# Routing of the first L1 expert layer, issued inside the second dense L0 expert stage

**Profiler page.** How to read it: one execution, slowest core, us unless ns; L and a number is a source line. 1 busy time by engine, 2 the same in 40 slices (tenths; PEclk the granted TensorE clock), 3 DMA queues, 4 the chain that set the end, 5 groups by cost and what they waited for, 6 DMA issues and landing times.

```text
span 1176.7 us, 17000 instructions
## 1 busy us (share of the span) xinstructions
PE 985.9 (84%) x4796; PEld 786.1 (67%) x4796; DVE 813.2 (69%) x2536; ACT 649.1 (55%) x1287; POOL 644.5 (55%) x599
## 2 busy tenths in 40 slices
PE   4999999988889999997665499997289963999980
PEld 3888888866668888886444488776157753877760
DVE  6777787757777777776544477776389834777774
ACT  4666665677645555554110367666278712767663
POOL 1666666633336666665577266667116763566661
PEclk9999999999999999999555699999599956999995
DMA  9960000000000000000011676762311116676637
GB/s 327 412 279 1 0 0 0 1 1 0 2 1 1 1 0 0 0 0 1 28 49 54 214 251 235 245 228 83 114 36 34 47 42 218 214 249 235 241 104 227
DMA packets 44918, 122.79 MB, mean 104 GB/s; under 512 B 8240, under 2 KB 21168, under 8 KB 38960
## 3 DMA queue, kind: packets, MB, share of 16 engines
q1 hardware_dynamic: 34864, 101.24, 24.0%
q0 software_dynamic: 9984, 20.73, 5.6%
HBM read 31.25 MB, written 42.27 MB: 62 GB/s over the span
## 4 chain that ended last, share of the span: by engine, by line
PE 47%; POOL 18%; DVE 11%; issue 10%; DMA 10%; ACT 4%; DVEq 0%; POOLq 0%; SPq 0%; ACTq 0%
PE bank L807 12%; PE bank L803 11%; PE bank L804 11%; POOL slot_rows L497 10%; DMA y_rows<-ysb,to_row 7%; POOL y_rows L517 6%; PE bank L811 4%; PE bank L868 3%; DVE lo L1813 2%; POOL rstd L439 2%; PE bank L1054 1%; DVE work L1488 1%; DMA y_pairs<-y_rows 1%; PE bank L824 1%; DVE ysb L1782 1%
## 5 line engine op out<-in xcount | busy, mean ns | idle before, releaser
L464 POOL TENSOR_TENSOR lo<-work,hi 128x512 fp32r<-128x512 f32 (+1 forms) x176 | 227.4, 1292 | 171.3 <-ACT hi L603 171.2
L517 POOL DMA_INDIRECT y_rows<-ysb,to_row x184 | 194.1, 1055 | 144.6 <-DVE ysb L1782 92.2
L603 ACT ACTIVATE hi<-work 128x512 fp32r<-128x512 f32 (+1 forms) x176 | 111.0, 631 | 101.3 <-DVE work L1439 100.8
L1429 DVE TENSOR_TENSOR work<-work,bank 128x512 f32<-128x512 f32 (+1 forms) x176 | 120.4, 684 | 53.7 <-ACT work L609 47.3
L497 POOL DMA_INDIRECT slot_rows<-row,pos x128 | 125.2, 978 | 50.0 <-issue 35.7
L803 PE MATMUL bank<-xh,w_high 128*128 128x512 f32 (+1 forms) x352 | 141.2, 401 | 2.3 <-ACT work L609 1.6
L1813 DVE TENSOR_TENSOR lo<-work,hi 128x512 fp32r<-128x512 f32 x184 | 127.0, 693 | 17.7 <-ACT hi L678 14.3
L807 PE MATMUL bank<-xl,w_high 128*128 128x512 f32 (+1 forms) x352 | 139.1, 395 | 0.0
L804 PE MATMUL bank<-xh,w_low 128*128 128x512 f32 (+1 forms) x352 | 138.9, 395 | 0.0
L676 ACT ACTIVATE work<-bank,staged 128x512 f32<-128x512 f32 x184 | 129.6, 706 | 6.4 <-PE bank L807 6.1
L1439 DVE TENSOR_TENSOR work<-work,bank 128x512 f32<-128x512 f32 (+1 forms) x176 | 120.4, 684 | 12.8 <-DVE work L1429 2.1
(11 more groups left out here) (222 smaller groups left out, 2300.8 us busy)
## 6 DMA issues: line engine op xcount, KB each, us to landing
staged<-experts SPq DMA_DIRECT2D x46, 1028.0 KB, 5.0
slot_rows<-row SPq DMA_DIRECT2D x1, 19008.0 KB, 51.4
xg<-slot_rows SPq DMA_DIRECT2D x46, 264.0 KB, 3.9
y_pairs<-y_rows SPq DMA_DIRECT2D x16, 512.0 KB, 5.1
experts_raw<-w_all SPq DMA_DIRECT2D x2, 2048.0 KB, 14.1
y_rows<-ysb,to_row POOLq DMA_INDIRECT x184
w_raw<-w_all SPq DMA_DIRECT2D x4, 520.0 KB, 7.5
slot_rows<-row,pos POOLq DMA_INDIRECT x128, 2.3
```

Of the source, the lines that this page charges most:

```text
L464: nc.gpsimd.tensor_tensor(lo[0:M, n, :], work[0:M, 1, n, :], hi[0:M, n, :].bitcast(F32), ALU.subtract).then_inc(s_ul, 1)
L517: nc.gpsimd.indirect_dma_start(y_rows[:], bass.IndirectOffsetOnAxis(to_row[:, t % 4, b:b + 1], 0), ysb[:, t % 2, b, :], None).then_inc(m_s ...
L603: A(hi[0:M, n, :], work[0:M, 1, n, :], ACT.Copy).then_inc(s_uh, 1)
L1429: V.tensor_tensor(S, S, UP[(p + k) % 2][0:M, :], ALU.mult).then_inc(s_t, 1)
```

**Old kernel.**

| | before |
|---|---|
| median of 3 runs (lowest, highest) | 1183.1 us (1180.87, 1188.4) |
| the profiled execution's own time, its span | 1178.5 us, 1176.7 us |
| PE, DVE, ACT, POOL busy, of the span | 84%, 69%, 55%, 55% |
| chain that ended last, by engine | PE 47%, POOL 18%, DVE 11%, issue 10%, DMA 10%, ACT 4% |
| in that chain, the sends of L497 | 10% |

**Computes.**

```python
x = x + 0.5 * _L0_ffn_ref(_layernorm(x), ...)   # dense: 16 experts of 64, and a shared one of 352, for every token
x = x + _L0_attn_ref(_layernorm(x), ...)
x = x + 0.5 * _L0_ffn_ref(_layernorm(x), ...)   # the second dense L0 expert stage
x = x + 0.5 * _L1_ffn_ref(_layernorm(x), ...)   # the first L1 expert layer: 8 experts of 512, top 2 of 8
x = x + _L1_attn_ref(_layernorm(x), ...)
x = x + 0.5 * _L1_ffn_ref(_layernorm(x), ...)

def _L1_ffn_ref(x, Wr1, br1, Wr2, br2, W1, b1, W2, b2):
    h = gelu(xf @ Wr1.T + br1)                  # the router: 128 -> 64 -> 8
    probs = softmax(h @ Wr2.T + br2)
    w, idx = top_k(probs, 2)
    ...                                         # out = sum over the two experts chosen
```

**Change tried.** The second dense stage is no longer a loop over groups but written out (`ffn_groups_and`), and each engine's body of a group calls `route_beside(g, k)` after its part of chunk `k`. Group `g` of the stage carries the norm, transpose and first router layer of group `g-1`, the logits and top 2 of `g-2`, the ranks and five sends of `g-3`, and three sends of `g-4`. The routing's norm within the stage moves from VectorE to ScalarE. Its small results take free columns of `RB` (bank 6). What is left for after the stage stands in `finish_and_route` and, on GpSimd, in `route_rest`.

```diff
+        def ffn_groups_and(beside, occ, back, finish):
+            for g in range(GROUPS):
+                m, r, last = GROUPS + g, GROUPS * occ + g, g == GROUPS - 1
+                back(m, r, g, g % 2, None if last else (0, m + 1, r + 1, g + 1, (g + 1) % 2), None, beside)
+            finish(m, r, g)
 ...
 # GpSimd: in ffn0, behind the lo subtraction of chunk k
+                    if beside:
+                        beside(g, k)
 ...
-                for g in range(GROUPS):
-                    if g + 2 < GROUPS:
-                        route_power(g + 2)
-                    send_rows(g, range(TILES))
+            def route_beside(g, k):
+                if g == 0 and k == 0:
+                    pool.wait_ge(s_zero, 16)
+                if k == 4 and g >= 1:
+                    scale_and_shift(g - 1, 2 + (g - 1) % 2, m_ve, m_rstd, m_shift)
+                if k in (5, 6, 8, 9, 10) and g >= 3:
+                    i = (5, 6, 8, 9, 10).index(k)
+                    send_part(g - 3, copies[i:i + 1])
+                if k in (0, 2, 3) and g >= 4:
+                    i = 5 + (0, 2, 3).index(k)
+                    send_part(g - 4, copies[i:i + 1])
+
+            def route_rest():
+                send_part(GROUPS - 4, copies[5:8])
+                send_part(GROUPS - 3, copies[0:2])
+                route_power(GROUPS - 1)
+                send_part(GROUPS - 3, copies[2:8])
+                send_part(GROUPS - 2, copies)
+                send_part(GROUPS - 1, copies)
 ...
 # ScalarE
-                for g in range(GROUPS):
-                    route_xT(g, TB)
-                    route_gelu(g, bank[7])
+            def route_beside(g, k):
+                if k == 0 and g >= 2:
+                    route_gelu(g - 2, RB)
+                if k == 7 and g >= 1:
+                    route_norm(g - 1, (0, 1))
+                if k == 8 and g >= 1:
+                    route_norm(g - 1, (2, 3)).then_inc(m_xn, 1)
+                if k == 9 and g >= 1:
+                    route_xT(g - 1, CB2[1 - g % 2])
+
+            def finish_and_route(m, r, g):
+                route_gelu(GROUPS - 2, bank[0])
+                take_y(r + 1)
+                route_xT(GROUPS - 1, bank[3])
+                route_gelu(GROUPS - 1, bank[7])
 ...
 # TensorE: in back0
                     if k + 1 == N0 and last:
+                        if beside and g >= 1:
+                            pe.wait_ge(m_xT, g)
                         spread0(m, r, p, N0)
 ...
                     if k == 1 and not is_first(g):
+                        if beside and g >= 2:
+                            pe.wait_ge(m_ge, g - 1)
                         out_T(s_yT, r)
 ...
+            def route_beside(g, k):
+                if k == 4:
+                    if g < GROUPS - 1:
+                        pe.wait_ge(s_xl, GROUPS + g + 2)
+                    else:
+                        pe.wait_ge(s_xo, 1 + GROUPS + g)
+                    if g >= 2:
+                        route_logits(g - 2, RB[:, LOG1_AT:], E1)
+                    if g >= 3:
+                        pe.wait_ge(s_ones, 1)
+                        route_rank(g - 3, RB[:, RANK1_AT:])
+                if k == 8 and g >= 1:
+                    pe.wait_ge(s_u, (GROUPS + g) * N0 + PAIRS)
+                    route_T(g - 1, CB2[1 - g % 2])
+                if k == 10 and g >= 1:
+                    if g < GROUPS - 1:
+                        route_hidden(g - 1, RB)
+                    else:
+                        pe.wait_ge(s_silu, (GROUPS + g) * N0 + N0 - 1)
+                        route_hidden(g - 1, bank[0])
+
+            def finish_and_route(m, r, g):
+                pe.wait_ge(s_t, r * N0 + N0 - 1)
+                route_rank(GROUPS - 3, bank[2])
+                down0(r, g % 2, N0 - 1)
+                out_T(s_yT, r + 1)
+                route_logits(GROUPS - 2, bank[1])
+                pe.wait_ge(m_pos, GROUPS - 2)
+                route_rank(GROUPS - 2, bank[2])
+                route_T(GROUPS - 1, bank[3])
+                route_hidden(GROUPS - 1, bank[7])
+                route_logits(GROUPS - 1, bank[5])
+                route_rank(GROUPS - 1, bank[4])
                 route_counts(0)
 ...
 # VectorE: in back0, between the two products of chunk k and behind them
-                    if nxt and k >= 5:
-                        some(routing, 2)
+                    if k >= 5:
+                        some(in_turns(routing, beside(g, k)) if beside else routing, 4 if beside else 2)
+                    elif beside:
+                        all_of(beside(g, k))
 ...
+            def place_and_choose(g):
+                if g == 2:
+                    dve.wait_ge(s_ids, 16)
+                if g >= 3:
+                    yield from place_steps(g - 3, RB[:, RANK1_AT:], grid(RANK1_AT, E1), grid(RANK1_AT + E1, 2))
+                if g >= 2:
+                    yield from choose_steps(g - 2, RB[:, LOG1_AT:], E1, RB[:, LOG1_AT:LOG1_AT + 2 * TILES],
+                                            RB[:, LOG1_AT + 2 * TILES:LOG1_AT + 2 * TILES + E1])
+
+            def route_beside(g, k):
+                if k == 3 and g >= 1:
+                    dve.wait_ge(s_xo, 1 + GROUPS + g)
+                    return head_steps(g - 1, True)
+                return beside_of[g] if k >= 5 else iter(())
+
+            def finish_and_route(m, r, g):
+                route_place(GROUPS - 3, bank[2])
+                add_out(g, m + 1)
+                dve.wait_ge(s_xo, 1 + GROUPS + m - GROUPS + 1)
+                route_head(GROUPS - 1)
+                route_choose(GROUPS - 2, bank[1])
+                route_norm(GROUPS - 1)
+                route_place(GROUPS - 2, bank[2])
+                route_choose(GROUPS - 1, bank[5])
+                route_place(GROUPS - 1, bank[4])
```

More of the change, by code:

```diff
@@ L59 @@
 TAB_SB = (3, 8)
+LOG1_AT, RANK1_AT = 256, 288
 BIG = 1.0e30
@@ L183, in program @@
         rt = sb("rt", [P, 2, TILES * E0])
-        minus_m = sb("minus_m", [P, 2, TILES])
-        shift = sb("shift", [P, 2, TILES])
+        minus_m = sb("minus_m", [P, 4, TILES])
+        shift = sb("shift", [P, 4, TILES])
         mx = sb("mx", [P, 8, TILES])
@@ L236, in program @@
         m_chain, m_x = sem("m_chain"), sem("m_x_updated")
-        m_ve, m_rstd, m_xn, m_T, m_xT = (sem("m_" + n) for n in ("var_eps", "rstd", "xn", "transposed", "xT"))
+        m_ve, m_rstd, m_shift, m_xn, m_T, m_xT = (sem("m_" + n) for n in ("var_eps", "rstd", "shift", "xn", "transposed", "xT"))
         m_hid, m_ge, m_lg, m_mask, m_rank, m_pos = (sem("m_" + n) for n in ("hidden", "gelu_r", "logits", "mask", "rank", "pos"))
@@ L451, in route_exp, with ffn0 @@
                 nc.gpsimd.tensor_tensor(gates[:, 1], euler[:, 0:2 * TILES], gates[:, 0], ALU.pow).then_inc(r0["exp"], 1)
-            def ffn0(m, r, g, p, nxt, to):
+            def ffn0(m, r, g, p, nxt, to, beside=None):
                 for k in range(N0):
@@ L487, in _ @@
             front0(0, 0, 0, 0)
-            def send_rows(q, tiles=range(TILES)):
-                send_part(q, [(j, k) for j in tiles for k in (0, 1)])
             def send_part(q, part):
@@ L501, in route_power @@
                 power(m_ve, m_rstd, q, 2 + q % 2)
[L503 to L506, removed]
-                for g in range(GROUPS):
-                    if g + 2 < GROUPS:
-                        route_power(g + 2)
-                    send_rows(g, range(TILES))
+            copies = [(j, k) for j in range(TILES) for k in (0, 1)]
+            def route_beside(g, k):
[16 more added lines that the diff above has]
+                send_part(GROUPS - 1, copies)
             def scatter(u, i):
@@ L527, in attn1_and_route @@
                 power(a1["ve1"], a1["rstd1"], 2, 0)
-                copies = [(j, k) for j in range(TILES) for k in (0, 1)]
                 for n in range(1, GROUPS + 3):
@@ L542, in _ @@
             attn_groups(pool, step0, lambda n, p: route_exp(GROUPS))
-            ffn_groups(pool, 1, 0, 1, ffn0, none)
-            route_rows()
+            ffn_groups_and(route_beside, 1, ffn0, none)
+            route_rest()
             moe(0)
@@ L595, in take_y, with back0 @@
                 A(yT[:], Y0[:], ACT.Copy).then_inc(s_yT, 1)
-            def back0(m, r, g, p, nxt, to):
+            def back0(m, r, g, p, nxt, to, beside=None):
                 def high(k):
@@ L637, in route_gelu, with route_norm @@
                 A(hr[0:64, :], src[0:64, :], ACT.Gelu, bias=cst("br1", 64)).then_inc(m_ge, 1)
-            def route_rows():
-                for g in range(GROUPS):
-                    route_xT(g, TB)
-                    route_gelu(g, bank[7])
+            def route_norm(q, tiles):
+                b, p = q % ROW_RING, 2 + q % 2
+                act.wait_ge(s_zero, 16)
+                act.wait_ge(m_shift, q + 1)
+                if q >= ROW_RING:
+                    act.wait_ge(m_rows[b], 16 * 2 * TILES * (q // ROW_RING))
+                    act.wait_ge(m_T, q - ROW_RING + 1)
+                for j in tiles:
```

(68 more changed lines are left out.)

**Forecast.** TensorE was taken to bound the second dense stage and GpSimd's sends the routing behind it. 1183 - 68 saved behind the stage + 22 matmuls + 8 late arrivals = 1145 us, range 1129 to 1167.

**Effect.** The kernel now needs 1.0% less time.

| | before | with the change |
|---|---|---|
| median (lowest to highest) | 1183.28 us (1180.87 to 1188.4, 4 runs) | 1170.36 us (1167.94 to 1174.36, 4 runs) |
| ratio, 95% interval | | 0.9897 [0.987, 0.9925] |
| the profiled execution's own time, its span | 1178.5 us, 1176.7 us | 1174.36 us, 1172.4 us |
| stage: first `lo` subtraction's start to last one's end | 341.42 to 552.07: 210.6 us | 342.16 to 606.99: 264.8 us |
| from there to the end of the 64th send | 104.7 us (656.82) | 36.4 us (643.40) |

The kernel became 12.9 us faster, 1.0%. In the traces the 64th send ends 13.4 us earlier: the stretch behind the stage lost 68.3 us, and the stage gained 54.2.

A forecast was written before the change was run, and what follows sets the result against it.

The forecast's parts named there:

- The stretch behind the stage: After the second dense stage's last `lo` subtraction: 27 sends (34 us) and one power remain, 105 to about 37 us, 68 saved.
- The routing's own matmuls in the stage: Inside the second dense stage, on TensorE: about 3.5 us a group at full clock, six to seven groups, some 22 us added.
- Late arrivals of the other engines: Inside the stage: some subtractions come late and TensorE waits, also for table loads and VectorE's extra work; 8 us, an estimate.
- The reason given for that term: In a stage group GpSimd, with sends and power, would be busy 28 of 30 us, so some subtractions come late.
- VectorE's added time: In each stage group VectorE gets 4.5 us more work on 20.9; counted among the reasons for the 8 us.
- hides most: ScalarE's Silu/Gelu switches, two table loads of 1.28 us for each of six groups, mostly hidden by double-buffered gate and up.
- The strongest case for a slower kernel: In the stage TensorE pays sends (47), table loads (15) and its own 22: 84 against 68 saved, 1199 us; chance 0.04.

**Why the prediction was wrong.**

The prediction put the time at 1145 us; 1170.36 was measured. To the 1183 us of before it added three terms, and it gave a reason for the last.

- The stretch behind the stage: 27 sends and a power in place of 64 sends, 105 us down to 37, 68 saved. Measured: 104.7 us before, 36.4 after, 68.3 saved. Right, and the last group's own chain did fit beside the sends of the groups before it. The close match has some luck: 34 us of sends and 1 of power make 35 and not the 37 written, and 28 sends, one more than counted, stand there.
- The routing's own matmuls in the stage, on the engine that bounds it: 22 us. Measured: 21.7. Right.
- Late arrivals of the other engines: 8 us, "an estimate". This is the step that failed, by its size. The stage grew by 54.2 us, so 32.5 came from everything but the routing's own matmuls, four times the term. These 24.5 us too many are nearly the whole gap of 25.4 between forecast and measurement.
- The reason given for that term was, first, that GpSimd would be busy 28 of 30 us in a group. It was not short of time: 26.10 of 35.80 us in the fifth of the eight groups, which carries eight sends. What mattered was what each engine has to do, and wait for, ahead of the work that TensorE needs, and busy shares do not show it.

**The main cause of the measured outcome:** the change saves 68.3 us behind the dense stage and gives 54.2 back in it. Of these, 21.7 us are the routing's matmuls on TensorE, which was already busy all the time; 32.5 us are delays, because small steps stand ahead of the dense work in the in-order streams of VectorE, ScalarE and GpSimd: the routing's, and in the first two groups the dense gate's own, taken at double pace. TensorE idled 18.3 us in the stage, 13.5 of them for VectorE's first product of a chunk, where before it had idled 0.8 in all. No single step is the cause. With four of them taken away together the stage fell from 264.8 to 241.5 us, so 23.4 of the 32.5 us are shown; about 9 were not isolated. Only the first of the four changed nothing but an order; the others took work away, moved it to another engine or out of the stage, so that there it is the cost of the work at its place that is shown, and that its place alone makes the cost is argued from the timelines. Alone:

- VectorE took the dense gate's small steps four at a time where it had taken two, in groups 0 and 1 with no routing beside them. It came to a wait for GpSimd's power with TensorE's next product still behind it: a wait of 3.06 us in place of 0.62. The first group, which carries no routing, lasted 30.6 us; with the old pace there 26.8 (1.0 us of the difference is a stretch at half clock that went with it). The stage fell by 6.8 us and the kernel took 1160.56 us, ratio to before 0.9837 [0.9794, 0.9879]. The prediction counted VectorE's added time (4.5 on 20.9 us) and did not read its order.
- Gelu between Silus: two table loads of 1.283 us for each of six groups, with a Silu in place of the six Gelus 7.6 us less. Groups at full clock in both runs lost 1.3 to 1.4 us for each Gelu, some 8 us in all: the prediction's "hides most" held for only about half of the 15.4 us of loads.
- VectorE's 128x4 operation on the mean was held until GpSimd's subtraction ended, up to 1.91 us (median 1.37) where the same shape took 0.17 to 0.28 without that subtraction, ahead of a product. With it on GpSimd the stage fell by 7.5 us, about 1 of them through fewer stretches at half clock. The prediction had no such term. Another form of the same operation on VectorE left the hold as it was, 1.36 us in the median, and the stage at 263.8 us.
- Sends between subtractions: with them two groups later, so that the fifth group has none, that group fell from 35.9 to 32.2 us, and the stage by 6.6 with 16 sends fewer in it. The kernel gained nothing by it, 1183.82 us, because those sends then stand behind the stage.

The strongest case for a slower kernel had TensorE pay every send and every table load in full. It did not: the loads cost about half, and eight sends of 1.0 us cost a group 3.7 us.

**What to carry to other kernels.**

When work moves from a stretch where engines wait into one that an engine bounds, sum it on the bounding engine, and then read, for every other engine, what the new work stands in front of: an instruction that waits for a third engine ahead of a product costs its wait, however low the busy share. Doubling the pace of an interleaved chain can bring an engine too early to a wait, also where the new work is absent. A group that carries none of the new work and still became longer (here the first, 26.8 to 30.6 us) is the cheapest sign of that.

**What the runs showed of the hardware.**

VectorE's small `tensor_scalar` operations with all operands in SBUF were held while GpSimd's 128x512 subtraction ran, and ended 0.02 to 0.05 us after it: 0.82 to 1.91 us for 128x4 elements, 1.17 to 1.20 for 128x8, against 0.17 for either shape with GpSimd idle and 0.28 for 128x4 under a send. Products with an operand in PSUM, and the statistics, ran at their usual length. The Trainium skill's "SBUF — State Buffer", in "Who interferes with whom", says that a VectorE instruction in a 2-port mode, which a `tensor_scalar` can enter, contends with GpSimd for a shared port pair and that one of the two then blocks in full, and that one with two SBUF inputs contends with a GpSimd instruction that reads SBUF; by that rule neither `tensor_scalar` nor `scalar_tensor_tensor`, the two forms tried, would escape, and the runs agree (median 1371 and 1358 ns). It also says that whichever issues first gets the pair. In groups 1 to 3 GpSimd's subtraction had begun 0.5 us before VectorE's instruction, which agrees; in groups 4 to 7 VectorE's began first by its record, under a send (at 553.00 us in group 6), and the subtraction, from 553.38, still went ahead of it.

TensorE's granted clock fell to half (1.2 of 2.4 GHz) three times inside the stage, for 3.4 us each (windows view):

```profile
360.50:363.90 3.40, 3.30 (x8) 2.55 (x9) 3.16 (x13) 1.11 (x2) 0.99 (x1) 0.50 0.00 0
452.70:456.10 3.40, 3.40 (x10) 2.63 (x9) 3.40 (x23) 2.00 (x4) 1.56 (x2) 0.50 0.00 0
524.30:527.70 3.40, 3.40 (x9) 2.67 (x9) 3.40 (x24) 1.95 (x4) 1.59 (x3) 0.51 0.00 0
```

Before the first, TensorE had idled 2.10 us; before the others its last waits were 0.46 and 1.36 us, some 5 us earlier; but after a wait of 2.2 us, up to 392.1, none came. Before the change TensorE was busy 209.94 of the stage's 210.70 us, and the clock stayed full. The stretches came at other places from run to run. That TensorE's waits bring them on is suggested by some of this, not shown.
